# The last value projections of a batch chunk by chunk, and a projection evicted ahead of the transposed squares

**Trace summary.** One profiled execution on the slowest core, in us unless ns is written; L12 is line 12 of the kernel. 1 busy time (PEld: TensorE's weight loads), 2 busy tenths in 40 slices (PEclk: granted clock), 3 DMA queues, 4 the chain that ended last, 5 costly groups with the idle time before them and its releaser, 6 DMA issues.

```text
span 3156.8 us, 40264 instructions
## 1 busy us (share of the span) xinstructions
PE 2947.6 (93%) x12864; PEld 2388.4 (76%) x12864; DVE 2015.6 (64%) x2581; ACT 1472.3 (47%) x2126; POOL 1902.5 (60%) x1130
## 2 busy tenths in 40 slices
PE   5899899898999999999999999989989999998996
PEld 4678787787877878878777777878778787787875
DVE  6575766657666575766657667576665756666562
ACT  4354544535445454544535445444454544535352
POOL 4565656656666475665657557565665756646564
PEclk9899999999999999999999999999999999999998
DMA  6768767677777767868677686776777778686765
GB/s 235 236 208 247 254 216 257 224 233 256 227 259 228 247 217 246 282 194 276 210 235 269 214 281 212 244 256 224 248 238 238 235 237 268 208 278 204 240 227 171
DMA packets 265782, 747.99 MB, mean 237 GB/s; under 512 B 18720, under 2 KB 18720, under 8 KB 257312
## 3 DMA queue, kind: packets, MB, share of 16 engines
q1 hardware_dynamic: 130320, 477.16, 48.2%
q10 hardware_dynamic: 135312, 268.46, 24.9%
HBM read 437.27 MB, written 308.28 MB: 236 GB/s over the span
## 4 chain that ended last, share of the span: by engine, by line
PE 54%; DMA 23%; issue 8%; DVE 6%; POOL 5%; ACT 2%; SPq 1%; ACTq 1%; DVEq 0%; POOLq 0%
PE ring L770 27%; DMA turned<-squares_dram 20%; PE attended L770 13%; PE bank L770 13%; POOL turned L397 4%; DVE y_lo L607 2%; DVE neg_max L612 1%; DMA squares_dram<-blocks 1%; DVE blocks L620 1%; ACT turned_hi L482 1%; DMA out_dram<-rows 1%; DVE bn L579 1%; POOL probs L391 1%; SPq L293 1%; ACT y_hi L461 1%
## 5 line engine op out<-in xcount | busy, mean ns | idle before, releaser
L397 POOL TENSOR_TENSOR turned<-turned,turned_hi 128x1024 fp32r<-128x1024 f32 x512 | 1229.8, 2431 | 107.7 <-ACT turned_hi L482 106.8
L391 POOL TENSOR_SCALAR probs<-probs,row_scale 128x1024 f32<-128x1024 f32 x512 | 576.6, 1128 | 1101.0 <-DVE row_scale L616 1100.5
L476 ACT ACTIVATE probs<-bank,neg_max 128x1024 f32<-128x1024 f32 x512 | 572.3, 1118 | 1081.5 <-DVE neg_max L612 1053.4
L770 PE MATMUL ring<-y_hi,w_now 128*128 128x512 f32 x3072 | 974.7, 392 | 19.3 <-DVE y_lo L607 9.1
L612 DVE TENSOR_REDUCE neg_max<-bank 128x1 f32<-128x1024 f32 x512 | 609.8, 1216 | 202.5 <-PE bank L770 191.7
L770 PEld LDWEIGHTS ring<-y_hi,w_now 128*128 128x128 f32 x3072 | 580.4, 189 | 146.0 <-issue 14.8
L482 ACT ACTIVATE turned_hi<-turned 128x1024 fp32r<-128x1024 f32 x512 | 519.7, 1052 | 360.3 <-DMA turned<-squares_dram 360.2
L620 DVE STREAM_TRANSPOSE blocks<-probs 128x1024 f32<-128x1024 f32 x512 | 632.2, 1236 | 77.7 <-DMA squares_dram<-blocks 65.1
L770 PE MATMUL ring<-y_lo,w_now 128*128 128x512 f32 x1536 | 600.2, 391 | 0.0
L770 PE MATMUL bank<-k_hi,q_hi 128*128 128x512 f32 x1024 | 422.8, 413 | 85.4 <-ACT probs L476 72.5
L770 PE MATMUL attended<-turned_hi,v_hi 128*128 128x512 f32 x1024 | 414.4, 405 | 85.4 <-POOL turned L397 84.9
(11 more groups left out here) (57 smaller groups left out, 2602.7 us busy)
## 6 DMA issues: line engine op xcount, KB each, us to landing
squares_dram<-blocks SPq DMA_DIRECT2D x512, 512.0 KB, 8.1
turned<-squares_dram ACTq DMA_DIRECT2D x256, 1024.0 KB, 10.2
w_now<-w_split_dram SPq DMA_DIRECT2D x62, 1536.0 KB, 13.2
x_in<-x_dram SPq DMA_DIRECT2D x64, 512.0 KB, 8.0
rows<-x_dram SPq DMA_DIRECT2D x128, 256.0 KB, 5.6
out_dram<-rows SPq DMA_DIRECT2D x128, 256.0 KB, 8.9
w_split_dram<-w_now SPq DMA_DIRECT2D x2, 1536.0 KB, 8.9
blocks<-w_qkv_dram SPq DMA_DIRECT2D x2, 768.0 KB, 8.2
```

Of the source, the lines that this page charges most:

```text
L391: pool.tensor_scalar(probs[:, t, :], probs[:, t, :], row_scale[:, t:t + 1], 1.0, ALU.mult, ALU.mult).then_inc(probs_ready, 1)
L397: pool.tensor_tensor(turned[:, :, pair, :], turned[:, :, pair, :].bitcast(F32), turned_hi[:, :, pair, :].bitcast(F32), ALU.subtract).then_ ...
L476: act.activation(probs[:, t, :], scores_of(t), ACT.Exp, bias=neg_max[:, t:t + 1], accum_out=row_sum[:, t:t + 1]).then_inc(exp_ready, 1)
L770: done = nc.tensor.matmul(psum, left, right, start=(m == 0), stop=(m == final))
```

**Old kernel.**

| what | value |
| --- | --- |
| time, median of 3 runs (lowest, highest) | 3174.81 us (3170.0, 3185.31) |
| the profiled execution: its time, its span | 3158.57 us, 3156.8 us |
| TensorE matmul busy in the span | 2947.6 us (93%) |
| VectorE, ScalarE, GpSimd busy | 2015.6 us (64%), 1472.3 us (47%), 1902.5 us (60%) |
| mean DMA rate over the span | 236 GB/s |
| TensorE in step 4 of one batch, 1325 to 1346 us | 21.00 us of 21.00, granted clock 1.00 |
| TensorE in the next stretch, 1346 to 1359 us | 6.76 us of 13.00, granted clock 0.84 |

**Reference program.**

```python
x: (16, 512, 32, 32) float32          # 16 batches, 512 channels, 1024 positions, 4 heads of 128
mean, var = over (c, h, w) of one batch
y = (x - mean) / sqrt(var + 1e-5) * gn_weight + gn_bias
y = y.reshape(b, 512, 1024).transpose(0, 2, 1)
q, k, v = split(y @ qkv_w.T + qkv_b, 3)          # each (b, 4 heads, 1024, 128)
attn = softmax(q @ k.T / sqrt(128))              # (b, 4, 1024, 1024)
o = (attn @ v) reshaped to (b, 1024, 512)
return x + (o @ out_w.T + out_b)
```

**Modification.** TensorE runs the two halves of v for head 3 in turns, chunk by chunk of y, and signals after each of the first three chunks (`y_used`). ScalarE, which waited for both halves before the first new `y_hi` chunk, waits for the chunk's signal instead; the place of the four `y_hi` chunks in its program order (behind the step's last `high_part`) stays. VectorE evicts a step's first remaining projection before its wait for saved `blocks` and its first square, and each later one a square earlier. The last batch keeps its plain projections.

```diff
                     if s == 4 and not last:
-                        act.wait_ge(ring_ready, place.count(("vt", 3, 1)))
                         for c in range(CC):
+                            if c < CC - 1:
+                                act.wait_ge(y_used, (CC - 1) * b + c + 1)
+                                act.sem_inc(act_turn, 1)
+                            else:
+                                act.wait_ge(ring_ready, place.count(("vt", 3, 1)))
+                                act.sem_inc(act_turn, 1)
                             y_part(b + 1, c)
...
                     if results and results[0][0] == "mean":
                         finish_next()
+                    if results:
+                        finish_next()
                     if scored:
                         saved(b, s + AHEAD - 1)
...
+                def last_values():
+
+                    both = ("vt", 3, 0), ("vt", 3, 1)
+                    pe.wait_ge(ring_free, place.count(both[1]) - RING)
+                    for c in range(CC):
+                        for result in both:
+                            done = project_y(psum_of(place, result), 3, V, result[2], PASSES * c, PASSES * (c + 1))
+                            if c == CC - 1:
+                                done.then_inc(ring_ready, 1)
+                        if c < CC - 1:
+                            done.then_inc(y_used, 1)
+
...
-                    for result in results:
-                        fill(result)
+                    if s == 4 and not last:
+                        fill(results.pop(0))
+                        last_values()
+                    else:
+                        for result in results:
+                            fill(result)
```

More of the change, by code:

```diff
@@ L202, in attention_program @@
         act_turn = sem("act_turn")
+        y_used = sem("y_used")
         staged = [blocks[:, :, :, :].rearrange("p g c n -> p (g c n)")[:, 0:PIECE],
```

**Predicted.** TensorE was taken to bound the kernel nearly everywhere. Terms of 0 us, 5 us gained and 7 us lost summed to about +2 us, so no change: 3176 us, between 3145 and 3203 us.

**After the run.** The edit cost 2.0% of the run time.

The kernel became slower: 3238.98 us (3238.25 to 3240.61, three runs) against 3174.81 us, a ratio of 1.0197 with a 95% interval of 1.0156 to 1.0238. That is 64 us, or 4.3 us in each of the 15 batches that have a next batch. The profiled execution spans 3236.4 us against 3156.8 us.

The account below looks back on a forecast made before the run.

Parts of the forecast that it names:

- The new y can't start earlier: Behind step 4: letting y_hi start before the v projections end gains 0 of TensorE's 62 us wait for probs.
- The squares slip by about one square, 1.2 us: On VectorE, where the first projection isn't ready: it stands still instead of turning a square, so squares come 1.2 us later.
- Most of the slip vanishes in VectorE's idle time, 0.5 us a batch: Before VectorE's next maxima: idle time absorbs most of the squares' slip, leaving 0.5 us a batch, 7 us lost.
- q_lo a square earlier, 5 us gained: On VectorE: q_lo comes a square earlier; of TensorE's 12.5 us wait for it, 5 us counted as gained.
- The way to the slower side: Late squares delay saving DMA, turned load and maxima of steps 2 and 3: 19 us, 3194 us; slower had chance 0.25.

**Why the prediction was wrong.**

The main cause of the measured slowdown is VectorE's early eviction: with it alone the kernel took 3241.97 us, 2.26% over the kernel before, and with the chunk order alone 3167.84 us, within 0.2% of it. A projection that was moved to the front and isn't ready holds up the squares behind it in VectorE's program. The saving DMA waits for the squares, and VectorE's next maxima stand behind them. In a step 7 the first square started 4.88 us behind the step's o_lo (the low part of an attention result, from whose start a step is counted here) before, and 7.36 us after, when VectorE stood 2.31 us for k_hi. The Trainium skill (PSUM — Partial Sum Buffer, section "Engine vs sequencer instructions") says that the queues of ScalarE, VectorE and GpSimd are strict FIFO; by that rule a square can't overtake the waiting k_lo, and this trace agrees, with the 2.48 us by which the square came later.

**The new y can't start earlier: right.** The prediction gave 0 us for letting y_hi follow the value projections, as ScalarE was held by the turned DMA and by its own order. With the change ScalarE still stood 3.56 us for that DMA in one step 4. The chunk order alone measured a ratio of 0.9996 (0.9979 to 1.0013).

**The squares slip by about one square, 1.2 us: right in kind, low in size.** VectorE's wait for k_hi grew from 104.3 to 219.5 us and that for q_hi from 50.4 to 120.5 us. The last square of steps 1 to 7 ended 0.7 to 2.9 us later, 1.6 us on average (means over batches 2 to 14 of each profiled execution, as all means here). In one step 7 it came 2.4 us later: behind k_lo stood one square more (1.2 us), an output projection that had moved in front of it (0.9 us) and a longer wait for the second k_hi (0.4 us).

**Most of the slip vanishes in VectorE's idle time, 0.5 us a batch: this step failed.** The loss is 64 us over 15 batches, 4.3 us each. The runs show where it is passed on:

- Step 7's late squares push a whole train of transfers. Saves, weights, stores of rows and reload of rows are issued by one queue in this order; on average the last square ended 1.7 us later and the reload went out 1.9 us later. Step 8 then waits for rows, TensorE for the ring banks behind them, and step 8 grew from 31.39 to 33.25 us. With the old order in step 7 alone, squares and reload were back within 0.1 us, step 8 took 31.44 us, and the kernel took 35.4 us more than before instead of 64.2 us: about 29 us. The prediction hadn't this path at all: it followed the squares' DMA to the turned load, and not to the transfers behind it in the queue.
- With the early eviction in steps 1 to 3 alone the kernel took 15.6 us more than before. In steps 1 and 2 the statistics of the next x stand between the squares and the next maxima, and VectorE had no idle time there to lose. In step 1 the slip was passed on whole: with that kernel the last square ended 1.2 us later and the step took 1.1 us longer, with the whole change both 2.0 us. Step 2 took 21.33 us, as before (21.30 us).
- When ScalarE wrote the first high part earlier in the step, the kernel took 40.7 us more than before instead of 64.2 us. Standing for a high part that isn't there is then probably a cause, and not only the order of eviction and squares; what the earlier high part gains without the early eviction was not measured. This overlaps with the two parts above and isn't to be added to them.

The first two make about 45 of the 64 us, if they add. No run isolated the rest; in the trace step 6 grew by 1.3 us (22.41 against 21.14 us), an estimated 19 us over 15 batches, where TensorE waits longer for turned (1.8 against 0.6 us a batch). It isn't VectorE's wait for q_hi: with the first high part earlier that wait fell to 0.42 us there, and step 6 took 22.73 us. It comes with the early eviction in the steps behind step 3, for with that in steps 1 to 3 alone step 6 took 21.17 us. Nor is the second turned load of step 6 issued later: it goes out 1.2 us ahead of the step's o_lo in both kernels, but its high part starts 13.6 instead of 12.2 us behind o_lo. The saves of step 5's squares, which now go out 1.1 us later and so nearer to that load, are a likely reason; that is argued, not shown.

**q_lo a square earlier, 5 us gained: wrong.** TensorE's wait for q_lo grew from 12.5 to 32.4 us. In steps 2, 4 and 6 q_lo did come earlier, 7.9 instead of 8.2 to 8.3 us behind o_lo. But TensorE's waits stand in steps 1 and 3, and there q_lo came 0.9 and 0.7 us later because q_hi did: ScalarE writes it behind a turned part, and that part's high part started 0.9 and 0.7 us later, though its load was issued no later than before.

**The way to the slower side** was named as late squares that delay the saving DMA and the maxima of steps 2 and 3, with 19 us, and taken as unlikely. The early eviction in steps 1 to 3 alone cost 15.6 us, near that size, though more than the maxima can be in it; the turned load that opens the new y is no part of it, for step 4 took 27.43 us against 27.90 us. The larger loss came through step 7.

**What to carry to other kernels.**

On an engine that works in order, move an operation forward only if its input is there at the new place: compare when the producer ends with when the consumer would now begin, step by step. Here the first eviction stood 2.31 us for its high part in six of the eight steps. Follow a late operation to everything that its queue issues behind it, not only to its own reader. And a wait that shrinks in the list (y_lo for y_hi, from 44.0 to 2.9 us) proves a gain only if the waits of the engine that bounds the kernel shrink as well.

**What the runs showed that I had not expected.**

- The early eviction can go with shorter steps where its input is ready: with the first high part written earlier as well, steps 2 and 3 took 20.24 and 19.95 us against 21.30 and 20.27 us before. How much of that is the eviction's and how much ScalarE's order was not separated.
- A longer wait can cost nothing: with the old order in step 7, VectorE stood 46.7 us in all for rows in front of step 8's squares, against 27.5 us before, and step 8 took 31.44 us against 31.39 us.
- SyncE's queue takes 4.8 us to issue the four saves of a unit's squares, and 4.9 us for four stores of rows, and the weights and stores follow the saves almost without a gap; the reload waits for the stores. In the batch shown lateness at its head was handed on nearly in full: 2.4 us at the saves, 2.3 us at the reload.
- A transfer that is issued at the same place of a step can land later: the second turned load of step 6 went out 1.2 us ahead of o_lo in both kernels, and its high part started 1.3 us later with the change.
